# The values' bias as a matmul of two rows, and the values split out of the projection bank

**Profiler page.** One profiled execution on the slowest core, in us unless ns is written; L12 is line 12 of the kernel. 1 busy time (PEld: TensorE's weight loads), 2 busy tenths in 40 slices (PEclk: granted clock), 3 DMA queues, 4 the chain that ended last, 5 costly groups with the idle time before them and its releaser, 6 DMA issues.

```text
span 2625.8 us, 50199 instructions
## 1 busy us (share of the span) xinstructions
PE 2262.9 (86%) x14352; PEld 1972.9 (75%) x14352; DVE 2304.7 (88%) x5192; ACT 1869.5 (71%) x3907; POOL 1755.2 (67%) x1592
## 2 busy tenths in 40 slices
PE   5898888888788898898878888898797888888978
PEld 4777777777677777776767777777676777777767
DVE  7999999995799999999579999999858999999985
ACT  3777777773577777777357777777735777777773
POOL 3777777772577777776257777777526777777752
PEclk8999999998899999999989999999998999999989
DMA  3211122121221211122121111111202221111121
GB/s 114 51 47 46 49 53 51 43 65 41 54 51 48 52 47 45 50 51 59 39 64 48 46 49 49 50 49 44 72 26 64 51 52 47 46 47 51 47 65 33
DMA packets 83814, 135.13 MB, mean 51 GB/s; under 512 B 11936, under 2 KB 29984, under 8 KB 83488
## 3 DMA queue, kind: packets, MB, share of 16 engines
q1 hardware_dynamic: 83488, 131.29, 18.8%
HBM read 59.94 MB, written 4.19 MB: 24 GB/s over the span
## 4 chain that ended last, share of the span: by engine, by line
DVE 42%; PE 24%; issue 22%; POOL 5%; ACT 3%; DMA 2%; DVEq 1%; SPq 0%; ACTq 0%; POOLq 0%
PE zp L381 11%; DVE wt L740 7%; DVE e_sb L816 7%; PE sc L381 6%; DVE raw L781 6%; PE mb L381 5%; DVE acc L842 4%; DVE swp L782 4%; DVE v_sb L740 3%; DVE den L827 3%; POOL v_sb L1092 2%; DVE wqkv L740 2%; DVE zt L740 2%; DMA swp<-raw 2%; PE tp L440 2%
## 5 line engine op out<-in xcount | busy, mean ns | idle before, releaser
L1049 POOL TENSOR_TENSOR e_sb<-e_sb,sg 128x128 f32<-128x128 f32 (+7 forms) x512 | 730.3, 1426 | 217.4 <-ACT e_sb L613 217.1
L381 PE MATMUL zp<-wt,v_sb 128*128 128x256 f32 x3840 | 522.2, 289 | 69.0 <-DVE acc L842 66.0
L381 PE MATMUL sc<-qk 128*128 128x512 f32 (+2 forms) x2304 | 562.0, 371 | 19.0 <-DVE neg_max L822 9.2
L381 PEld LDWEIGHTS zp<-wt,v_sb 128*128 128x128 f32 x3840 | 495.1, 195 | 95.6 <-issue 81.2
L1037 POOL TENSOR_TENSOR swp<-swp,raw 128x512 f32<-128x512 f32 x256 | 334.9, 1308 | 217.4 <-DVE swp L782 217.4
L381 PEld LDWEIGHTS sc<-qk 128*128 128x128 f32 x2304 | 381.8, 192 | 74.7 <-issue 17.4
L1031 POOL TENSOR_TENSOR sg<-sg,mask_sb 128x128 bf16<-128x128 bf16 x512 | 309.2, 604 | 185.5 <-ACT sg L607 179.9
L816 DVE CUSTOM_DVE_ANT_0 e_sb<-sc,sg 128x128 f32<-128x128 f32 (+7 forms) x512 | 381.6, 745 | 58.4 <-POOL sg L1031 58.4
L440 PE MATMUL tp<-id_sb,e_sb 128*128 128x128 f32 x2304 | 361.1, 281 | 78.9 <-DVE wt L740 51.1
L613 ACT ACTIVATE e_sb<-e_sb,neg_max 128x128 f32<-128x128 f32 (+7 forms) x512 | 396.6, 775 | 36.0 <-DVE neg_max L822 18.9
L740 DVE TENSOR_TENSOR wt<-tp,wt 128x512 fp32r<-128x512 f32 (+3 forms) x768 | 399.0, 546 | 11.3 <-ACT wt L581 11.3
(11 more groups left out here) (75 smaller groups left out, 3268.6 us busy)
## 6 DMA issues: line engine op xcount, KB each, us to landing
swp<-raw SPq DMA_DIRECT2D x512, 128.0 KB, 2.3
w_stage<-w_attn SPq DMA_DIRECT2D x136, 256.0 KB, 3.2
e_sb<-x SPq DMA_DIRECT2D x5, 1024.0 KB, 5.5
bias_sb<-biases SPq DMA_DIRECT2D x34, 130.0 KB, 2.3
acc<-x SPq DMA_DIRECT2D x4, 1024.0 KB, 5.8
out<-acc SPq DMA_DIRECT2D x8, 512.0 KB, 3.2
swp<-w_gu SPq DMA_DIRECT2D x8, 352.0 KB, 3.3
raw<-w_gu SPq DMA_DIRECT2D x8, 352.0 KB, 5.4
```

What stands on the lines that cost most here:

```text
L381: last = nc.tensor.matmul(dst, stat[a], mov[c], start=start and n == 0, stop=stop and n == 2, skip_group_check=not check)
L1049: nc.gpsimd.tensor_tensor(e, e, sg_tile(tile), ALU.mult).then_inc(w_ready, 1)
```

**Starting point.**

| | before |
|---|---|
| device time, median of 3 | 2635.33 us (2627.47 to 2635.6) |
| span of the profiled execution | 2625.8 us |
| TensorE (PE) busy | 2262.9 us, 86% |
| VectorE (DVE) busy | 2304.7 us, 88% |
| ScalarE (ACT) busy | 1869.5 us, 71% |
| GpSimd (POOL) busy | 1755.2 us, 67% |
| granted TensorE clock, mean | 0.969 of full speed |

**Computes.**

```python
x = x + attn(layernorm(x));  x = x + ffn(layernorm(x))

def attn(x):                                   # W_Q, W_K, W_V: 16 x 256 x 128
    q, k = rotary(x @ W_Q + b_Q), rotary(x @ W_K + b_K)
    v = x @ W_V + b_V                          # the values, touched here
    scores = where(causal, q @ k.T / sqrt(128), 0)
    sgn, max_v = sign(scores), max(abs(scores), axis=-1)
    w = sgn * exp(sgn * scores - max_v)
    z = (w / (sum(abs(w), axis=-1) + 1e-6)) @ v
    return z @ W_O + b_O                       # summed over the heads
```

**Modification.** The bias of the values is added inside the projection: two rows of ones (partitions 0 and 32 of `rows`) times the bias's high half (row 0 of `bv`) and low half (row 32), as one more matmul of 256 columns for each tile, all other rows being zero. VectorE makes the two bias rows once for each pair of heads. ScalarE then rounds the values straight out of the PSUM bank, a slot earlier than before, and VectorE subtracts straight out of the bank; the bank is free after that subtraction. In VectorE's slot the low half of the values moves from before the low half of z to after it. `wt` is split into two tensors of which one is a tile shorter, and `swp` takes the place of `vraw` in the feed-forward part.

```diff
@@ -131,12 +131,13 @@
         qk = sb("qk", [P, 2, 2, 2, SEQ], F32R)
-        wt = sb("wt", [P, 2, 2, TILES, 2 * P], F32R)
+        wt = [sb(f"wt{k}", [P, 2, TILES - 1 + k, 2 * P], F32R) for k in range(2)]
         zt = sb("zt", [P, 2, 2, 2 * P], F32R)
...
         w_stage = sb("w_stage", [P, WS_RING, W_CHUNK])
-        vraw = sb("vraw", [P, 2, 2 * DH])
+        bv = sb("bv", [P, 2, 2 * DH], F32R)
+        rows = sb("rows", [P, P], F32R)
         e_sb = sb("e_sb", [P, E_AT[-1]])
...
@@ -408,11 +411,13 @@
                     t = 2 * unit + j
+                    half = bank[:, 256 * j:256 * (j + 1)]
                     for k in range(KD):
-                        last = product(bank[:, 256 * j:256 * (j + 1)], [xt[:, q, k, P * t:P * (t + 1)] for q in range(2)],
-                                       [wqkv[:, ring, q, k, 2, :] for q in range(2)], k == 0, k == KD - 1)
+                        product(half, [xt[:, q, k, P * t:P * (t + 1)] for q in range(2)],
+                                [wqkv[:, ring, q, k, 2, :] for q in range(2)], k == 0, False)
+                    last = nc.tensor.matmul(half, rows[:, :], bv[:, ring, :], start=False, stop=True)
                 last.then_inc(vp_ready, 1)
-                bank_user[0] = (vraw_ready, n + 1)
+                bank_user[0] = (v_lo, n + 1 + VRAW_RING)
 
...
@@ -481,6 +486,7 @@
                         pe.wait_ge(ws_lo, it * ITER_WS + W_CHUNKS * (pair + 1) - 1 + WS_RING)
+                        pe.wait_ge(bv_ready, it * 2 + pair + 1)
                     project_v(it * ITER_VP + n, pair % 2, unit)
...
@@ -526,10 +532,12 @@
             pe.wait_ge(ident_in, 16)
+            pe.wait_ge(rows_ready, 4)
             norm_transposes(0, range(2 * KD), LN1_BANKS)
...
                 pe.wait_ge(ws_lo, b * (ITERS * ITER_WS) + W_CHUNKS - 1 + WS_RING)
+                pe.wait_ge(bv_ready, b * PAIRS + 1)
 
...
@@ -538,12 +546,12 @@
                 for unit in range(2, 4):
-                    pe.wait_ge(vraw_ready, b * BATCH_VP + unit - 1)
+                    pe.wait_ge(v_lo, b * BATCH_VP + unit - 1 + VRAW_RING)
                     project_v(b * BATCH_VP + unit, 0, unit, first_v_bank(unit))
...
                     scores(tile, b * ITERS)
-                bank_user[0] = (vraw_ready, b * BATCH_VP + 4)
+                bank_user[0] = (v_lo, b * BATCH_VP + 4 + VRAW_RING)
                 for s in range(FIRST_SLOT):
...
@@ -595,9 +603,10 @@
 
-            def v_high(n, ring, unit):
-                act.wait_ge(vraw_ready, n + 1)
-                copy(v_sb[:, ring, 0, 2 * unit:2 * unit + 2, :], vraw[:, :, :]).then_inc(v_hi, 1)
+            def v_high(n, ring, unit, bank=mb):
+                act.wait_ge(vp_ready, n + 1)
+                copy(v_sb[:, ring, 0, 2 * unit:2 * unit + 2, :],
+                     bank[:, :].rearrange("p (t n) -> p t n", n=2 * DH)).then_inc(v_hi, 1)
 
...
@@ -629,12 +638,12 @@
                     act.wait_ge(tp_ready, it * ITER_CHUNKS + n + 1)
-                    copy(wt[:, tile // 2 % 2, 0, at:at + count, P * (i % 2):P * (i % 2 + 1)],
+                    copy(wt[tile // 2 % 2][:, 0, at:at + count, P * (i % 2):P * (i % 2 + 1)],
                          tp[:, n % TP_RING, 0:P * count].rearrange("p (j n) -> p j n", n=P)).then_inc(wt_hi, 1)
...
 
-                vp = vp_at(s - 2, last)
+                vp = vp_at(s - 1, last)
                 if vp:
...
@@ -685,15 +694,15 @@
                 for c in range(2):
-                    v_high(b * BATCH_VP + c, 0, c)
+                    v_high(b * BATCH_VP + c, 0, c, first_v_bank(c))
                     qk_high(b * BATCH_PJ + c, c, 0)
...
                     signs(tile, b * ITERS)
-                v_high(b * BATCH_VP + 2, 0, 2)
+                v_high(b * BATCH_VP + 2, 0, 2, first_v_bank(2))
                 qk_high(b * BATCH_PJ + 2, 2, 0)
                 qk_high(b * BATCH_PJ + 3, 3, 0)
-                v_high(b * BATCH_VP + 3, 0, 3)
+                v_high(b * BATCH_VP + 3, 0, 3, first_v_bank(3))
                 for s in range(FIRST_SLOT):
...
@@ -781,19 +790,19 @@
 
-            def v_bias(n, ring, bank=None):
-                dve.wait_ge(vp_ready, n + 1)
-                dve.wait_ge(v_lo, n + 1)
-                bank = mb if bank is None else bank
-                for j in range(2):
-                    last = nc.vector.tensor_tensor(vraw[:, j, :], bank[:, 256 * j:256 * (j + 1)],
-                                                   bias_sb[:, ring, 0:2 * DH], ALU.add)
-                last.then_inc(vraw_ready, 1)
-
-            def v_low(n, ring, unit):
+            def v_low(n, ring, unit, bank=mb):
                 dve.wait_ge(v_hi, n + 1)
                 at = slice(2 * unit, 2 * unit + 2)
-                low(v_sb[:, ring, 1, at, :], vraw[:, :, :], v_sb[:, ring, 0, at, :]).then_inc(v_lo, 1)
+                low(v_sb[:, ring, 1, at, :], bank[:, :].rearrange("p (t n) -> p t n", n=2 * DH),
+                    v_sb[:, ring, 0, at, :]).then_inc(v_lo, 1)
+
+            def v_bias_rows(pairs, ring, loads):
+
+                dve.wait_ge(bias_in[ring], loads * 16)
+                take_waits(dve)
+                nc.vector.tensor_copy(bv[0:33, ring, :], bias_sb[0:33, ring, 0:2 * DH]).then_inc(bv_hi, 1)
+                dve.wait_ge(bv_hi, pairs + 1)
+                low(bv[32:33, ring, :], bias_sb[32:33, ring, 0:2 * DH], bv[32:33, ring, :]).then_inc(bv_ready, 1)
 
...
@@ -853,7 +862,7 @@
                     dve.wait_ge(wt_hi, it * ITER_CHUNKS + n + 1)
-                    hi, lo = [wt[:, tile // 2 % 2, q, at:at + count, P * (i % 2):P * (i % 2 + 1)] for q in range(2)]
+                    hi, lo = [wt[tile // 2 % 2][:, q, at:at + count, P * (i % 2):P * (i % 2 + 1)] for q in range(2)]
                     low(lo, tp[:, n % TP_RING, 0:P * count].rearrange("p (j n) -> p j n", n=P), hi).then_inc(wt_lo, 1)
...
@@ -865,22 +874,18 @@
                     maxima(s + 1, it)
-                vp = vp_at(s - 2, last)
-                if vp:
-                    n, pair, unit = vp
-                    v_low(it * ITER_VP + n, pair % 2, unit)
                 if projected_out:
...
                     n, pair, unit = vp
-                    if unit == 0:
-                        dve.wait_ge(bias_in[pair % 2], it * 16 + 16 * (pair // 2 + 1))
-                    v_bias(it * ITER_VP + n, pair % 2)
+                    v_low(it * ITER_VP + n, pair % 2, unit)
                 ws = w_split_at(s)
...
                     w_n = W_CHUNKS * (k + 2) + chunk
+                    if chunk == 1:
+                        v_bias_rows(it * 2 + k + 2, k % 2, it + 2)
                     if chunk == W_CHUNKS - 1:
...
@@ -916,34 +922,29 @@
             norm_low(0, range(2, 4), LN1_BANKS)
+            for ring in range(2):
+                v_bias_rows(ring, ring, 1)
             for n in range(W_CHUNKS - 1, ITER_WS):
...
             with dve.Fori(0, BATCH) as b:
-                def first_v_bias(unit):
-                    v_bias(b * BATCH_VP + unit, 0, first_v_bank(unit))
-
                 def first_rotate_parts(c):
...
                 def first_v_low(unit):
-                    v_low(b * BATCH_VP + unit, 0, unit)
+                    v_low(b * BATCH_VP + unit, 0, unit, first_v_bank(unit))
 
...
                 dve.wait_ge(y_done, b * 4 + Y_RING)
-                first_v_bias(0)
                 first_rotate_parts(0)
...
                 first_v_low(0)
-                first_v_bias(1)
                 first_rotate_parts(2)
                 first_v_low(1)
-                first_v_bias(2)
                 maxima(0, b * ITERS)
...
                 first_v_low(2)
-                first_v_bias(3)
                 first_v_low(3)
...
@@ -988,11 +989,11 @@
                         for k in range(2):
-                            last = nc.vector.tensor_tensor(vraw[:, k, :], tp[:, j, 256 * k:256 * (k + 1)], sdn_sb[:, :], ALU.mult)
+                            last = nc.vector.tensor_tensor(swp[:, 2, 256 * k:256 * (k + 1)], tp[:, j, 256 * k:256 * (k + 1)], sdn_sb[:, :], ALU.mult)
                         last.then_inc(y_scaled, 1)
                         dve.wait_ge(y_scaled, n + 1)
-                        rows = acc[:, 4 * c + 2 * j:4 * c + 2 * j + 2, :]
-                        nc.vector.tensor_tensor(rows, rows, vraw[:, :, :], ALU.add).then_inc(y_done, 1)
+                        rows_ = acc[:, 4 * c + 2 * j:4 * c + 2 * j + 2, :]
+                        nc.vector.tensor_tensor(rows_, rows_, swp[:, 2, :].rearrange("p (t n) -> p t n", n=DM), ALU.add).then_inc(y_done, 1)
 
...
@@ -1020,7 +1021,12 @@
                 for q in range(2):
-                    nc.gpsimd.memset(wt[:, r, q, 0, 0:P].bitcast(F32), 0.0).then_inc(zero_done, 1)
+                    nc.gpsimd.memset(wt[r][:, q, 0, 0:P].bitcast(F32), 0.0).then_inc(zero_done, 1)
+            nc.gpsimd.memset(bv[:, :, :].bitcast(F32), 0.0).then_inc(rows_ready, 1)
+            nc.gpsimd.memset(rows[:, :].bitcast(F32), 0.0).then_inc(rows_ready, 1)
+            for at in (0, 32):
```

(11 more changed lines are left out.)

**Estimate beforehand.** VectorE was taken as the fullest engine (2304.7 of 2625.8 us), TensorE close at 2262.9. The path gain was 79 - 17 (TensorE) - 15 (ScalarE) = 47 us, so 2635 - 47 = 2588 us, range 2550 to 2632.

**Outcome.** The edit cost 2.9% of the run time.

The changed kernel takes 2708.61 us (median of 4 runs, 2704.66 to 2712.27), the kernel before on the same chip 2634.16 us: a ratio of 1.0291, 95% interval 1.0272 to 1.0309. It is 74 us slower; 46 us faster had been forecast.

What follows compares the result with a forecast made beforehand.

Steps and rivals of the forecast that it cites:

- The step that failed: VectorE's bias rows: about 34 splits at an estimated 0.8 us each, two instructions of 410 ns, 27 us added.
- VectorE's saving: VectorE: bias adds of 89.1 + about 6 us removed, low half 51 us less, rows 27 us more; net about 119 us less.
- The gain on the path: TensorE's output projection waits for z's low half; with z ahead of the values, most of 79 us goes.
- ScalarE's wait: ScalarE waits at the head of its slot for the value projection: some 15 us against the gain.
- TensorE's price: 256 added matmuls of 256 columns, 0.133 us each, 34 us; about half on the path, 17 us.
- The strongest way to slower: ScalarE waits for the projection before its exp, 2.1 us per head later: 132 lost against 119 saved, about 2650 us; slower 0.11.

**Why the prediction was wrong.**

The forecast was 2588 us, 46 us faster; the change took 2708.61 us against 2634.16, 74 us slower. Tiles are counted from 0 to 15 in a pair of heads, and a pair's interval at tile 13 is the time from the first transpose of tile 13 to that of tile 14.

- **The main cause: making the two bias rows on VectorE in slot 13 of each pair of heads costs 88 us.** With the rows made once ahead of the loop, so that later pairs use a wrong bias, the changed kernel took 2620.38 us. With only these two instructions added to the kernel before (and `wt` in two tensors), it went from 2630.46 to 2682.04 us, 52 us. With the same two instructions two slots earlier the changed kernel took 2640.24 us, so 68 us are the place and 20 us the work. Most of the 36 us between 88 and 52 is tile 15: in the kernel before its interval shrank by 1.10 us a round with the rows, 31 us, and in the changed kernel it is as short with and without them (3.82 us).
- **The step that failed: the rows were priced as busy time.** The forecast put 27 us of them into the sum of VectorE's busy time, saw it net 119 us lower and took nothing for them on the path. They cannot be set off against instructions that left other slots. In slot 13 VectorE already had the maxima of 896 columns, the split of a weight chunk and two splits of weighted tiles, and its next slot has the low half of z, which TensorE waits for, right behind the maxima. There 1.3 us of rows delay z's low half by 1.9 us (the denominators' instruction lands on a longer one of GpSimd and takes 1.84 instead of 1.25 us), and TensorE stands idle for 3.04 us instead of 0.81. In 25 of 28 rounds its granted clock then fell, typically to 0.66 over 5 us, where six matmuls take 1.49 us instead of 0.88. The interval at tile 13 is 7.96 us instead of 4.71. Where the clock stayed at 1.00 it is 6.75 us, so of the 91 us lost there 57 come without the lower clock and 34 with it.
- **VectorE's saving was mis-sized.** Net 119 us of busy time less was forecast; it fell by 22 us, from 2304.7 to 2282.7. The bias adds (95 us) and the low half (51 us) went as forecast. The rows cost 41 us instead of 27; the denominators grew by 24 us (124.0 to 148.0), and the rotation's second product by 28 (254.8 to 283.0). These five make 53 us less. All groups of VectorE together make 44 us less (2616.6 to 2573.1), and the other 22 us are that its neighbouring instructions overlap less, as busy time counts an overlap once. The extra time of denominators and rotation is not work: in the changed kernel 191 of the 256 denominators took over 0.2 us, and all 191 ended 0.02 to 0.03 us after an instruction of GpSimd; 205 of the rotation's second products took over 0.76 us, and 204 of these ended 0.54 to 0.56 us after one. So did all long low halves of the values in the kernel before, 62 of 128; out of PSUM none of 120 is long. The time that they had spent in this way (1079 ns against 681) moved in part to their neighbours. The cast of a bias row is held too: 32 of 34 took over 0.32 us, where the shortest took 0.28, and ended 0.14 to 0.15 us after an instruction of GpSimd. The Trainium skill's page "SBUF — State Buffer", section "SBUF: two separate sides", states that VectorE, in a 2-port mode or with two SBUF inputs against a GpSimd instruction that reads SBUF, and GpSimd take one shared port pair for a whole instruction, and the other blocks. By that rule, the trace agrees, with ends 0.02 us apart.
- **The gain on the path was right.** Taking z's low half ahead of the values' was to give most of 79 us; the interval at tile 7 fell by 1.43 us and that at tile 15 by 1.27 us, 76 us over the 28 pairs of heads that project values. Tiles 6 and 14 took 37 us more, which goes with ScalarE's wait below: with the rows out and ScalarE's order changed the four intervals are 2.85 us a round shorter than before, 80 us. With the rows out, TensorE's wait for z's low half fell from 137.3 to 65.0 us.
- **TensorE's price was near.** 17 us of the path were forecast for the 256 matmuls; without them the changed kernel took 2688.29 us, 20 us less.
- **ScalarE's wait was seen but sized too low.** 15 us were forecast. With the high half of the values behind the exp the changed kernel took 2690.07 us, 18.5 us less, and with the rows also out of the loop 2583.68 instead of 2620.38 us, 37 us less. A copy at the head of the slot that waits for the slot's last matmuls holds back the exp, and GpSimd and VectorE behind it: the interval at tile 6 is 5.59 us with it and 5.08 without.
- **The strongest way to slower was the wrong one.** It gave 2650 us and named ScalarE's wait ahead of its exp, which was a minor cause; it also set 132 us lost on the path against 119 us of VectorE's busy time, which is no gain on the path. The way that came true was not among the rivals.
- **The passage from batch to batch, not in the forecast.** From the first transposes ahead of a batch's feed-forward part to the first of the next batch's attention it takes 93.8 us instead of 89.8, and 91.8 to 94.2 in the variants of the changed kernel. At the start of the first batch TensorE idles 3.88 us for the low half of the values, which now frees the bank, instead of 3.01 for the bias add; over all four starts such waits are 33.4 us instead of 15.1. This was read from the traces alone and not tried.

With the rows out of the loop and ScalarE's order changed the kernel takes 2583.68 us, 1.8% faster than before, but with the bias rows left at those of the first two pairs its values are wrong. A correct kernel with both, the rows in slot 11 and the new order of ScalarE, was not run.

**What to carry to other kernels.**

In a kernel with fixed slots, price a small new instruction in the slot where it is put: what does the engine owe the others next, and when? The same 1.2 us, 32 times, cost 20 us in one slot and 88 us in a full one; the average busy share said nothing of it. A copy that now reads straight from PSUM also moves its wait to the head of another engine's queue, so look at what stands behind it there.

**What the runs showed of the hardware.**

- An idle stretch of TensorE can cost more than its length. Before, with 0.81 us idle ahead of the output projection at tile 13, the granted clock of the next 5 us was 1.00 in all 28 rounds. With 3.04 to 3.06 us idle there, it fell in 25 of 28 rounds of the changed kernel (0.66 to 0.71 in 24, 0.50 in one) and in 19 of 28 with the bias rows alone in the kernel before; in the others it stayed at 1.00. 0.66 is a mix of 2.4 and 1.2 GHz. The interval took 6.75 us where the clock stayed and 7.54 to 8.69 where it fell. The Trainium skill's page "TensorE: Matmul & The Clock Gate", section "What's actually happening", names these two levels, the lower one for an idle engine. The trace agrees.
- An instruction of VectorE on 2 elements a partition took 1.25 and 1.84 us, because it ended with GpSimd's instruction (245.98 and 245.96, 255.07 and 255.05, 251.50 and 251.48 us); the shortest of its kind took 0.15 us. Every one of them over 0.2 us ended so in the changed kernel, 191 of 191. Moving work in time changed the busy time of two groups that were not touched by 52 us.
- The subtraction for the low half of the values took over 0.76 us in 62 of 128 cases with both inputs in SBUF, and in none of 120 with one input in PSUM (0.68 us).
